# Two first products of the last expert stage issued inside the attention before it, its first gates one expert later, and two activation tables loaded by extra activations

## The edit

TensorE issues the first products of experts 0 and 1 of batch 0 in the second step of the attention's tail, one behind the router logits, one between the turn of the last attention output and its projection; the last stage then starts at expert 2. In batch 0 the gates' turn, the bias product, the turn and the logits of batch 1, and what ScalarE and VectorE do for them, come one expert later (the turn and the bias product two experts later in TensorE's order); VectorE makes the norm of batch 1 ahead of adding the bias. Two activations of one column, whose results are not used, are added on ScalarE: a silu in the tail of the first attention, and an exponential behind the key placement ahead of the last attention.

```diff
 # TensorE
+            def inner_last(b, p, e):
+                for c in range(NC):
+                    ins = pe.matmul(S_BANK[e % 4][:, P * c:P * (c + 1)], w1[:, e, P * c:P * (c + 1)], xnT[:, p, :],
+                                    start=True, stop=True)
+                ins.then_inc(s["h_ps"], 1)
...
                             if (b, g) == (B + 1, 0):
                                 moe_logits("moe3", 0, 0)
+                                pe.wait_ge(ld_moe3, 32 * E)
+                                pe.wait_ge(s["sx"], of("attn3", "sx", B - 1, NG))
+                                inner_last(0, 0, 0)
+                            if (b, g) == (B + 1, 2):
+                                inner_last(0, 0, 1)
...
                 def step(b, p, has):
+                    late = 1 if b == 0 else 0
                     for e in range(E):
-                        if e == 2 and isinstance(b, int) and b == 0:
-
+                        if (b, e) == (0, 2):
+                            pe.wait_ge(s["on"], of("attn3", "on", B - 1))
+                        if (b, e) == (0, 3):
                             pe.wait_ge(s["x"], of("attn3", "x", B - 1))
-                        if has(0):
-
-                            pe.wait_ge(s["hT3"], of(ph, "hT3", b, e + 1 - 4))
...
+                        if has(0) and (b, e) not in ((0, 0), (0, 1)):
+                            if (b, e) not in ((0, 2), (0, 3)):
+
+                                pe.wait_ge(s["hT3"], of(ph, "hT3", b, e + 1 - 4))
+                            inner_last(b, p, e)
...
-                        if e == 1 and has(0):
+                        if e == 1 + 2 * late and has(0):
                             turn_gates(b, p)
-                        if e == 2 and has(0):
+                        if e == 2 + 2 * late and has(0):
                             outer_bias(b, p)
-                        if e == 3 and has(1):
+                        if e == 3 + late and has(1):
                             moe_input(ph, b + 1, 1 - p)
-                        if e == 4 and has(1):
+                        if e == 4 + late and has(1):
                             moe_logits(ph, b + 1, 1 - p)
 # ScalarE
+                        if ph == "attn0" and (b, g) == (B, 1):
+                            act.activation(esum[:, 0, :], one[:, :], ACT.Silu)
...
-                        if e == 1 and has(0):
+                        if e == 1 + late and has(0):
                             copy_gates(b, p)
-                        if e == 3 and has(1):
+                        if e == 3 + late and has(1):
                             moe_copy_input(ph, b + 1, 1 - p)
-                        if e == 5 and has(1):
+                        if e == 5 + late and has(1):
                             moe_exponents(ph, b + 1, 1 - p)
...
                 for b in range(HB):
                     place_rest(b)
+                act.activation(esum[:, 0, :], one[:, :], ACT.Exp)
                 begin_attention("attn3")
 # VectorE
-                        if e == 2 and has(0):
+                        if e == 2 and has(0) and not late:
                             add_bias(b)
...
                             scaled(ph, b + 1, 1 - p).then_inc(s["xn"], 1)
+                        if e == 2 and late:
+                            add_bias(b)
-                        if e == 4 and has(1):
+                        if e == 4 + late and has(1):
                             moe_maximum(ph, b + 1, 1 - p)
-                        if e == 6 and has(1):
+                        if e == 6 + late and has(1):
                             moe_gates(ph, b + 1, 1 - p)
```

More of the change, by code:

```diff
@@ L1289, in step @@
                             ins.then_inc(s["y_ps"], 1)
-                        if e == 1 and has(0):
+                        if e == 1 + 2 * late and has(0):
                             turn_gates(b, p)
-                        if e == 2 and has(0):
+                        if e == 2 + 2 * late and has(0):
                             outer_bias(b, p)
-                        if e == 3 and has(1):
+                        if e == 3 + late and has(1):
                             moe_input(ph, b + 1, 1 - p)
-                        if e == 4 and has(1):
+                        if e == 4 + late and has(1):
                             moe_logits(ph, b + 1, 1 - p)
-                pe.wait_ge(ld_moe3, 32 * E)
                 straight(step, 1, 1)
```

## The computation

```python
x = x + attention_0(norm(x), ctx);  x = x + bitlinear_ffn(norm(x))      # silu(gate) * up, quantised
x = x + attention_1(norm(x), ctx);  x = x + moe_topk(norm(x))           # 8 experts, gelu
x = x + attention_2(norm(x), ctx);  x = x + expert_choice(norm(x))      # silu
x = x + attention_3(norm(x), ctx);  x = x + moe_top2(norm(x))           # the last stage:

P = softmax(x @ Wg);  P_norm = P * top2_mask / (sum(P * top2_mask) + eps)
h = gelu(x @ W1[e] + b1[e])                    # per expert, 128 -> 512, exact gelu
y = sum_e P_norm[:, e] * (h @ W2[e] + b2[e])   # 512 -> 128
```

## Where the time went without the edit

| what | us |
|---|---|
| median of 3 runs (lowest to highest) | 757.58 (756.92 to 758.24) |
| the profiled execution's own time | 758.79 |
| its span in the profile | 757.1 |
| TensorE matmuls busy | 601.2 (79%) |
| VectorE busy | 579.2 (77%) |
| ScalarE busy | 507.5 (67%) |
| last attention, scores to last projection | about 565 to 631.5 |
| last expert stage | 631.4 to the end |
| TensorE busy in one later batch of experts (646.0 to 661.7) | 15.70 of 15.70 |

### One profiled run, no edit

How to read it: one execution, slowest core, us unless ns; L and a number is a source line. 1 busy time by engine, 2 the same in 40 slices (tenths; PEclk the granted TensorE clock), 3 DMA queues, 4 the chain that set the end, 5 groups by cost and what they waited for, 6 DMA issues and landing times. The chain is left out here.

```text
span 757.1 us, 16017 instructions
## 1 busy us (share of the span) xinstructions
PE 601.2 (79%) x5147; PEld 491.9 (65%) x5150; DVE 579.2 (77%) x2623; ACT 507.5 (67%) x1102; POOL 297.5 (39%) x383
## 2 busy tenths in 40 slices
PE   6599777799898777767777553636987999999998
PEld 5466533566697666656666432426885667999998
DVE  8979899788618999999999999677457884333332
ACT  7478645698556888888888622212849887877785
POOL 7644101554035767767677665120024430000000
PEclk9789989899999999999999955556999999999999
DMA  4232364821300000000000210000060000000000
GB/s 140 33 47 14 82 208 95 226 51 32 57 1 3 0 1 2 1 2 2 1 1 2 65 41 8 0 0 1 3 223 1 1 3 1 6 5 8 6 5 8
DMA packets 37154, 26.20 MB, mean 35 GB/s; under 512 B 11286, under 2 KB 30798, under 8 KB 37071
## 3 DMA queue, kind: packets, MB, share of 16 engines
q1 hardware_dynamic: 37071, 25.18, 13.9%
HBM read 19.92 MB, written 3.67 MB: 31 GB/s over the span
## 5 line engine op out<-in xcount | busy, mean ns | idle before, releaser
L2203 DVE MATCH_REPLACE8 sb_shared<-sb_v,sb_shared 128x128 f32<-128x128 f32 x512 | 135.5, 277 | 0.0
L582 POOL TENSOR_TENSOR sb_rstd<-sb_ve,sb_minus_half 128x1 f32<-128x1 f32 x48 | 27.2, 567 | 220.2 <-DVE sb_ve L1898 207.1
L2197 DVE MAX8 sb_v<-sb_shared 128x8 f32<-128x128 f32 x512 | 110.4, 279 | 0.2 <-ACT sb_shared L1650 0.2
L1126 PE MATMUL bank<-sb_w,sb_hT 128*128 128x128 f32 x512 | 71.1, 283 | 34.6 <-ACT sb_id_rep L1659 33.2
L1126 PEld LDWEIGHTS bank<-sb_w,sb_hT 128*128 128x128 f32 x512 | 64.2, 195 | 39.2 <-ACT sb_hT L1628 38.7
L1755 ACT ACTIVATE sb_k_part<-bank,sb_b_col 128x128 f32<-128x128 f32 x256 | 70.7, 389 | 26.7 <-PE bank L1279 26.6
L2317 DVE SCALAR_TENSOR_TENSOR sb_x_res<-bank,sb_gates,sb_x_res 128x128 f32<-128x128 f32 x64 | 22.4, 351 | 72.2 <-PE bank L1287 72.2
L1565 ACT COPY sb_pt_sb<-bank 128x512 f32<-128x512 f32 x96 | 57.1, 595 | 26.8 <-PE bank L969 25.9
L2061 DVE TENSOR_REDUCE sb_mx<-bank 128x4 f32<-128x512 f32 x96 | 65.5, 682 | 7.6 <-PE bank L870 7.4
L2069 DVE TENSOR_TENSOR sb_p_sb<-bank,sb_mx 128x512 f32<-128x512 f32 x96 | 66.8, 696 | 5.8 <-DVE sb_mx L2061 0.5
L904 PE MATMUL bank<-sb_ctx_tok,sb_w 128*128 128x128 f32 x512 | 69.7, 280 | 0.0
(11 more groups left out here) (334 smaller groups left out, 1401.3 us busy)
## 6 DMA issues: line engine op xcount, KB each, us to landing
sb_w<-in_L_ffn_w SPq DMA_DIRECT2D x16, 256.0 KB, 5.2
sb_k_st<-key_parts SPq DMA_DIRECT2D x64, 64.0 KB
sb_w<-in_L_ffn_W SPq DMA_DIRECT2D x16, 256.0 KB, 4.6
key_parts<-sb_k_part SPq DMA_DIRECT2D x6, 512.0 KB, 6.5
sb_k_part<-key_parts SPq DMA_DIRECT2D x4, 512.0 KB, 8.0
sb_k_st<-sb_k_part SPq DMA_DIRECT2D x48, 32.0 KB
sb_w<-in_L_ffn_W_down SPq DMA_DIRECT2D x2, 456.0 KB
sb_w<-in_L_ffn_W_up SPq DMA_DIRECT2D x1, 682.0 KB
```

The lines of the kernel that those rows point to most:

```text
L1126: ins = pe.matmul(Y_BANK[1][:, 0:D], hT[:, e % 2, c, :], w2[:, e, c, :], start=(c == 0), stop=(c == NC - 1))
L2197: found[j] = own.mark(dve.max(v8[:, r, j, rnd, :], src[:, r, j, :]))
L2203: ins = dve.match_replace(sel[:, r, j, :], v8[:, r, j, rnd, :], src[:, r, j, :], TAKEN)
```

## On the chip

New time over old: 0.9946, so faster.

The kernel after the change took 753.38 us (median of 4 runs, 753.16 to 753.74) against 757.58 us before: 4.20 us less, ratio 0.9946 (95% interval 0.9933 to 0.996). The profiled execution took 753.33 us, its span is 751.5 us. The forecast was 755.2 us with 753.8 as the lower end, so the direction was right and the gain was 1.8 times as large as forecast.

The account below looks back on a forecast made before the run. The prediction took the last stage as bound by TensorE and ScalarE as busiest in the last attention's first batches. Handover 1.4, exponential load 1.0 and silu nothing sum to 2.4 us off 757.58: 755.2 us, range 753.8 to 756.7.

Parts of the forecast that it names:

- The handover: Entry to the experts: early first products fill TensorE's waits, second products start 2.2 us earlier; 1.7 us at most, 1.4 likely.
- The load in front of the first weights: Start of the last attention: the 1.28 us exponential table load moves into ScalarE's 4.18 us pause; gain 1.0 us.
- The feared delay: At the experts' entry: the early products push the last output's turn by about 0.5 us, its projection by about 0.9.
- The silu load: Quantised stage: moving this table load gains nothing, as VectorE takes up the first silu at 96.91 us without idle time.
- The slower side: Delayed projection and gates hold up the experts by 0.9 us, attention's loop swallows the load's gain: 758.5 us; chance slower 0.03.

Follow-up runs that it names:

- the handover alone: The whole change without its two extra activations (silu and exponential), timed against the kernel before: 756.43 us, ratio 0.9981 (0.9969 to 0.9994).

## Looking back

### Why the forecast had the direction and missed the size

The main cause of the measured 4.2 us is the start of the last attention: the table load that stood there cost its own wait and TensorE's clock behind it. Moving the exponential table's load into ScalarE's pause shortened the stretch from the second copy of queries to the router's logits by 2.45 us (61.78 to 59.33), and with that one activation alone it was 59.32 us. The handover to the experts gave 1.58 us, and 1.58 us again without the two extra activations. Together that is 4.03 us of the 4.20 measured.

**The load in front of the first weights: its own part right, its consequence missed.** The forecast counted 1.0 us, from a load of 1.28 us that lay on the chain of waits. Here the step failed: the stretch won 2.45 us, since the term left out what the wait did to TensorE's clock. The load itself was worth 1.02 us: that is the difference between the kernel with the load in place and TensorE's pauses filled with products of the identity (60.34 us) and the kernel with only the load moved (59.32 us). The other 1.44 us, the difference of that kernel to the one before, are put down to TensorE's clock; 1.30 us of them stand in the first products. From the copy of queries to the first products behind the load TensorE was busy for 0.77 us of 3.30 us; then its granted clock fell to 0.50, the 1.2 GHz level, in the middle of the next products, and 26 matmul instructions took 4.40 us at a mean of 0.61 where they take 3.10 us at 2.4 GHz. With the pauses filled, and the load left where it was, the clock stayed at 1.00 and the piece took 3.10 us. This rests on traces: in time the kernel with the filled pauses won nothing (757.31 us against 757.10), as in its trace the clock fell at the handover and cost 1.26 us there. The trace before had shown the slow products: transposes of 0.60 us took about 1.05 us there. The forecast read only ScalarE's rows and the chain, and the chain books such time to TensorE's lines, not to the pause that caused it.

The Trainium skill says in "TensorE: Matmul & The Clock Gate", section "What's actually happening", that the array has a level of 1.2 and one of 2.4 GHz and that the gate goes by how busy TensorE has lately been; the traces agree, with 0.50 behind the pause in four of four traces and 1.00 with the pause filled.

The load's price itself came out well. In "ScalarE: Activation LUTs", section "What ACT_TABLE_LOAD costs", the Trainium skill gives about 1283 ns for the load and about 1380 ns more for a drain. The first agrees with 1.28 us in the rows. The second does not: before the change the load started 0.02 us behind the copy of queries and the exponential, at 570.20 us, 0.02 us behind the load's end, and the path won 1.02 us.

**The handover: right.** With two first products of the experts issued early, the forecast had the second products start 2.2 us earlier, 0.5 us of it given back to the bias product and the gates' turn, 1.4 us likely. The time from the logits to the first second product fell by 2.36 us (6.85 to 4.49), and from the logits to the end it fell by 1.58 us, so 0.78 us was given back, and not 0.5; without the two extra activations it was the same 123.60 us to the end. The feared delay was smaller: counted from the logits, the last output's turn came 0.28 us later (1.12 us instead of 0.84) and its projection 0.59 us later (2.12 instead of 1.53), and the second products still started 2.36 us earlier.

**The silu load: right, nothing.** The forecast gave nothing for the extra silu, which takes a table load off the front of the quantised stage. The first silu came earlier by 0.6 us counted from the copy ahead of it, but VectorE took it up behind its own quantising. From the last copy of head outputs (92.11 us before, 91.90 after) to the next attention's table load it was 47.32 us before and 47.40 us after.

**The slower side** (the handover's delay while the attention's loop swallows the load's gain) did not come: of the 1.40 us by which the wait for the load got shorter, 1.02 us were left at the end of the attention.

What stays open: the exponential alone and the handover alone gave about 1.8 and 1.4 us in time, 3.2 us together (1.6 and 0.7 us by the medians), and the whole change 4.2 us. The intervals of the parts are each about 2 us wide, so a plain sum is not excluded. The trace with the filled pauses shows how more could come: there the clock fell at the old handover and cost 1.26 us, and the change also shortens those pauses. Whether that happens often with the exponential alone is not shown; in its one trace it did not. With five copies on ScalarE in the load's place TensorE's next product waited 1.04 us and not 1.47, and the clock stayed at 1.00, so what length of wait costs the clock stays open too.

### What to carry to other kernels

A pause of TensorE ahead of dense products had two prices here: the wait (1.02 us), and the products behind it at the lower clock (1.44 us). Before a load or a wait is priced, the granted clock and the mean time of the products right behind it should be read, in slices of a few microseconds, since the mean over the stage (0.97 here) hides it. A table's load could be moved here into an earlier pause of ScalarE by one activation of one column: the load of 1.28 us and the activation of 0.20 us went into a pause of 4.18 us, and that stretch took no longer (15.30 us with them, 15.31 us without, both at full clock). Where a pause is filled with idle work, the pauses behind it should be read again: in the one trace with the pauses filled, the clock fell at the next handover, and the time won nothing.

### What was not expected of the hardware

The half clock had places in this program where it came every time and places where it came in some executions only. Behind the table load it stood in four of four traces that had the pause unfilled. In the scatter ahead of the last attention it stood in three of eight traces, not tied to one kernel (the kernel before in one of its three traces, the handover alone, the copies on ScalarE in the load's place), and cost 1.3 us: 16.62 to 16.66 us instead of 15.30 us. That may be part of why the kernel before scatters from 755.86 to 759.59 us on one chip; those runs have no traces that show it. The Trainium skill says in "TensorE: Matmul & The Clock Gate", section "What's actually happening", that the point at which the clock switches to its full level varies from run to run. Here it is whether the clock falls at all that varied, in three of eight traces, and no run shows why.
